# Router logits from the attention's own matmuls: centred gate weights carried with the values, and the pipeline's steps laid out anew

### What does this kernel compute?

```python
x: (32, 375, 128)                                     # 32 sequences, f32 all through
h = relu(three-token window of x @ w_tok + bias)      # (32, 373, 128)
n = layernorm(h)
scores = n @ W_qk @ n.T / sqrt(128) + 0.5 * (j - i), causal
h = h + softmax(scores) @ (n @ W_v.T + b_v)
n = layernorm(h)
affinity = softmax(n @ gate_weight, axis=-1)          # 16 experts
gating, index = top_k(affinity of one expert over the tokens of one sequence, 46)
y = gelu(n[index] @ w1[e] + b1[e]) @ w2[e] + b2[e]    # 16 experts, 46 tokens of each sequence
out = h + scatter_add(gating * y at index)
```

### What was edited?

Centred gate weights (gate_weight minus the mean of each column) are made once at the start, and their product with W_v, and with b_v. They stand beside W_v as 32 more columns: the value matmul then gives v, v times the gate weights, and xn times the gate weights. The weighted sum over tokens carries the first 16 of these along, so that the attention's part of the logits comes out of the same matmuls; the part of h itself is xn times the gate weights, divided by the first norm's rstd. VectorE adds the two and multiplies by the second norm's rstd, once for a group. The transposes of the second norm, their copy and the router matmuls are gone; the second norm's rows are still made, for the gather. More buffers hold v, h2 and the statistics, and every engine's step has a new order: gather for unit n stands with the attention of batch n + 11, the second FFN matmul with that of n + 13 or n + 14. In the new steps the attention of batch b is in step b + 24 on TensorE and VectorE and in step b + 22 on ScalarE.

In the diff the lines removed from ScalarE's and VectorE's steps are left out; the kernel above has them.

```diff
+    H2_BUFS = 4
+    MV_BUFS = 4
     X_BUFS = 3
     DELTA = 3
-    VCOL = D + 1
+    V_BUFS = 2 * G
+    PV_COLS = 1 + D + E
+    V_COLS = D + 2 * E
     SCALE = float(D) ** -0.5
     EPS = 1e-5
...
             def step(j):
-                load_tables(group_at(j + 44))
-                store_rows(j + 50)
-                next_x(j + 57)
-                store_slots(group_at(j + 47))
-                load_chosen(j + 40)
+                load_tables(group_at(j + 29))
+                store_rows(j + 33)
+                load_chosen(j + 24)
+                store_slots(group_at(j + 32))
+                next_x(j + 40)
 
             for j in STEPS:
                 step(j)
...
             def step(j):
-                scatter(j - 11, 1)
-                scatter(j - 10, 0)
+                scatter(j - 37, 0)
+                scatter(j - 37, 1)
...
+            def centre_gate():
+
+                pe.wait_ge(gate_loaded, 48)
+                pe.wait_ge(centring_ready, 1)
+                pe.wait_ge(vec_setup, 10)
+                mm(ps_y[:, 0:E], centring[:, :], w_gate_sb[:, :], start=True, stop=True).then_inc(gate_centred, 1)
+                pe.wait_ge(gate_copied, 1)
+                gate = w_all[:, D + E:D + 2 * E]
+                mm(ps_y[:, 0:E], w_v_sb[:, :], gate, start=True, stop=True)
+                mm(ps_y[0:BROWS, E:2 * E], b_v_sb[:, :].broadcast_to([P, BROWS]), gate, start=True, stop=True) \
+                    .then_inc(v_gate_done, 1)
+
...
             def project_v(b):
                 if not 0 <= b < B:
                     return
                 pe.wait_ge(xnT_copied, b + 1)
-                bank_free((xn2T_copied, b - 2, B),
-                          (attn_added, b - 1, B),
+                bank_free((attn_added, b - 1, B),
                           (v_copied, b - 1, B))
                 if b == 0:
-                    pe.wait_ge(attn_loaded, 48)
-                add_bias(ps_v, 1)
-                for tt in range(TILES):
-                    last = mm(ps_v[:, tt * P:(tt + 1) * P], xnT[b % 2][:, tt * P:(tt + 1) * P], w_v_sb[:, :],
+                    pe.wait_ge(attn_loaded, 32)
+                    pe.wait_ge(v_gate_copied, 1)
+                    pe.wait_ge(bias_ready, 2)
+                add_bias(ps_v, 1, V_COLS)
+                for tt in range(TILES):
+                    last = mm(ps_v[:, tt * V_COLS:(tt + 1) * V_COLS], xnT[b % 2][:, tt * P:(tt + 1) * P], w_all[:, :],
                               start=False, stop=True, skip_group_check=True)
                 last.then_inc(v_done, 1)
...
                     pe.wait_ge(pT_copied[part], b + 1)
                 pe.wait_ge(v_copied, b + 1)
                 bank_free((v_copied, b, B),
-                          (xn2T_copied, b - 2, B),
                           (attn_added, b - 1, B))
                 for tt in range(TILES):
                     for k in range(tt + 1):
-                        last = mm(ps_v[:, tt * VCOL:(tt + 1) * VCOL], probsT[b % 2][:, SO[tt] // P + k, :],
-                                  v[b % 2][:, k, :], start=(k == 0), stop=(k == tt))
+                        last = mm(ps_v[:, tt * PV_COLS:(tt + 1) * PV_COLS], probsT[b % 2][:, SO[tt] // P + k, :],
+                                  v[:, b % V_BUFS, k, 0:PV_COLS], start=(k == 0), stop=(k == tt))
                 last.then_inc(pv_done, 1)
 
-            def transpose_xn2(b):
-                if not 0 <= b < B:
-                    return
-                pe.wait_ge(xn2_ready, b + 1)
-                bank_free((attn_added, b + 1, B),
-                          (v_copied, b + 1, B),
-                          (xn2T_copied, b - 1, B))
-                for tt in range(TILES):
-                    last = tr(ps_v[:, tt * P:(tt + 1) * P], xn2[:, b // G % XN2_GROUPS, b % G, tt, :], ident[:, :])
-                last.then_inc(xn2_transposed, 1)
-
-            def route(b):
-                if not 0 <= b < B:
-                    return
-                pe.wait_ge(xn2T_copied, b + 1)
-                if (b - 1) % G == 0 and 0 < b - 1 <= B:
-                    pe.wait_ge(affT_copied, (b - 1) // G)
-                bank_free((relu_done, b + 5, B),
-                          (logits_kept, b - 1, B))
-                for tt in range(TILES):
-                    last = mm(ps_x[:, tt * E:(tt + 1) * E], xn2T[b % 2][:, tt * P:(tt + 1) * P],
-                              w_gate_sb[:, :], start=True, stop=True)
-                last.then_inc(logits_done, 1)
-
...
                 if not 0 <= n < UNITS:
                     return
                 pe.wait_ge(pick_ready, n + 1)
...
             def step(j):
-                transpose_xn(j + 1)
-                ffn2(j - 16, 0)
-                transpose_probs(j, 0)
-                transpose_xn2(j - 2)
-                transpose_probs(j, 1)
-                ffn1(j - 15, 1)
-                project_q(j + 1)
-                ffn1(j - 15, 0)
-                project_v(j)
-                route(j - 2)
-                scores(j + 1, 0)
-                transpose_tables(group_at(j - 8))
-                ffn2(j - 16, 1)
-                scores(j + 1, 1)
-                sum_values(j)
-                transpose_affinity(group_at(j - 3))
-                gather(j - 13, 0)
-                gather(j - 13, 1)
-                convolve(j + 4)
+                transpose_probs(j - 24, 0)
+                transpose_probs(j - 24, 1)
+                ffn1(j - 37, 0)
+                project_q(j - 23)
+                ffn1(j - 37, 1)
+                transpose_affinity(group_at(j - 26))
+                project_v(j - 24)
+                transpose_tables(group_at(j - 30))
+                ffn2(j - 38, 1)
+                scores(j - 23, 0)
+                scores(j - 23, 1)
+                sum_values(j - 24)
+                convolve(j - 20)
+                gather(j - 35, 0)
+                gather(j - 35, 1)
+                transpose_xn(j - 22)
+                ffn2(j - 37, 0)
 
             for j in STEPS:
...
-                if b >= 2:
-                    act.wait_ge(pv_done, b - 1)
-                else:
+                if b >= V_BUFS:
+                    act.wait_ge(pv_done, b - V_BUFS + 1)
+                    act.wait_ge(x_logits_ready, (b - V_BUFS) // G + 1)
+                elif b == 0:
                     act.wait_ge(vec_setup, 11)
-                A(v[b % 2][:, :, 0:D], ps_v[:, 0:SP].rearrange("p (t d) -> p t d", t=TILES), ACT.Copy).then_inc(v_copied, 1)
+                A(v[:, b % V_BUFS, :, 1:1 + V_COLS], ps_v[:, 0:TILES * V_COLS].rearrange("p (t d) -> p t d", t=TILES),
+                  ACT.Copy).then_inc(v_copied, 1)
...
+            act.wait_ge(gate_centred, 1)
+            A(w_all[:, D + E:D + 2 * E], ps_y[:, 0:E], ACT.Copy).then_inc(gate_copied, 1)
+
             def step(j):
+                exponents(j - 22, 0)
+                exponents(j - 22, 1)
+                copy_picked(j - 34, 1)
+                copy_xnT(j - 21)
+                relu(j - 19)
+                weigh(j - 36, 0)
+                bias(j - 35, 0)
+                copy_probs(j - 22, 0)
+                copy_q(j - 21)
+                square(j - 35, 0)
+                copy_probs(j - 22, 1)
+                copy_v(j - 22)
+                bias(j - 35, 1)
+                square(j - 35, 1)
+                tanh(j - 35, 0)
+                weigh(j - 36, 1)
+                normalise(j - 20)
+                tanh(j - 35, 1)
+                route_exp(group_at(j - 23))
+                copy_picked(j - 33, 0)
 
             for j in STEPS:
                 step(j)
...
                 last = V.memset(mv[i][:, :, :], 1.0)
+            V.memset(v[:, :, :, 0:1], 1.0)
+            last = V.memset(rstd_h2[:, :, :, :], 1.0)
             last.then_inc(vec_setup, 1)
             dve.wait_ge(pool_setup, 4)
             V.tensor_scalar(dist[:, :, :], dist[:, :, :], SLOPE, None, ALU.mult).then_inc(vec_setup, 1)
             V.tensor_copy(token_of_row[:, :], token_of_row_i[:, :]).then_inc(vec_setup, 1)
 
+            dve.wait_ge(v_gate_done, 1)
+            V.tensor_copy(bias_raw[:, D:D + E], ps_y[0:BROWS, E:2 * E]).then_inc(bias_split, 1)
+            V.tensor_copy(w_all[:, D:D + E], ps_y[:, 0:E]).then_inc(v_gate_copied, 1)
+            dve.wait_ge(bias_split, 5)
...
-                    ins = V.scalar_tensor_tensor(r[:, :], sq[:, :], 1.25 if n == 5 else 2.25, r[:, :],
-                                                 ALU.add, ALU.mult)
+                    if V_BUFS <= i < B:
+                        dve.wait_ge(xn_ready, i - V_BUFS + 1)
+                    for kept, b, cols in ((rstd_x, i, slice(0, TILES)), (rstd_h2, i - DELTA, slice(TILES, 2 * TILES))):
+                        if 0 <= b < B:
+                            ins = V.scalar_tensor_tensor(kept[:, b % V_BUFS, :, 0], sq[:, cols], 2.25, r[:, cols],
+                                                         ALU.add, ALU.mult)
                 ins.then_inc(rsqrt_vec, 1)
 
...
             def invert_sums(b):
```

(179 more changed lines are left out.)

168 lines of the change are left out of this document (43 added, 125 removed).

### What does the profiler show before the change?

How to read it: one execution, slowest core, us unless ns; L and a number is a source line. 1 busy time by engine, 2 the same in 40 slices (tenths; PEclk the granted TensorE clock), 3 DMA queues, 4 the chain that set the end, 5 groups by cost and what they waited for, 6 DMA issues and landing times.

```text
span 617.5 us, 11545 instructions
## 1 busy us (share of the span) xinstructions
PE 510.9 (83%) x3416; PEld 458.2 (74%) x3416; DVE 369.2 (60%) x1595; ACT 341.0 (55%) x869; POOL 302.3 (49%) x203
## 2 busy tenths in 40 slices
PE   4999999899999999999999999996866756764200
PEld 4789999779899999999989989994755546653200
DVE  5587778997667798666677977776622422231100
ACT  2566667465667666766776787574434435343300
POOL 2000000000056665666666666677757767677775
PEclk9999999999999999999999999999789888886755
DMA  6111221132245435454543365454444445333332
GB/s 219 30 52 51 51 52 51 26 107 76 63 68 79 75 39 115 81 80 73 82 77 55 31 125 69 77 80 54 76 59 53 59 56 75 30 33 33 30 32 24
DMA packets 63934, 40.07 MB, mean 65 GB/s; under 512 B 7083, under 2 KB 63617, under 8 KB 63617
## 3 DMA queue, kind: packets, MB, share of 16 engines
q0 software_dynamic: 26624, 12.07, 22.6%
q1 hardware_dynamic: 37249, 27.26, 16.4%
HBM read 20.86 MB, written 18.45 MB: 64 GB/s over the span
## 4 chain that ended last, share of the span: by engine, by line
PE 53%; POOL 17%; issue 13%; DMA 12%; DVE 2%; POOLq 1%; ACT 0%; SPq 0%; DVEq 0%
POOL out L338 17%; DMA out<-y,tab_idx 11%; PE bank L387 10%; PE bank L540 9%; PE bank L445 6%; PE bank L475 6%; PE bank L416 3%; PE bank L429 3%; PE bank L461 3%; PE bank L577 3%; PE bank L558 3%; PE bank L499 2%; PE bank L367 2%; PE bank L403 1%; PE bank L487 1%
## 5 line engine op out<-in xcount | busy, mean ns | idle before, releaser
L338 POOL DMA_INDIRECT out<-y,tab_idx x192 | 299.0, 1557 | 303.6 <-issue 219.6
L540 PE MATMUL bank<-pick,xn 128*128 128x184 f32 x768 | 138.9, 341 | 2.5 <-ACT u L713 2.3
L540 PEld LDWEIGHTS bank<-pick,xn 128*128 128x128 f32 x768 | 132.7, 207 | 3.9 <-issue 3.8
L739 ACT ACTIVATE y<-bank,tab_gate 128x128 f32<-128x128 f32 (+1 forms) x192 | 56.6, 365 | 116.5 <-DMA out<-y,tab_idx 102.1
L367 PE MATMUL bank<-bias_rows,chooser 96*128 96x384 bf16 x128 | 43.4, 339 | 69.5 <-ACT y L739 42.1
L1068 DVE SCALAR_TENSOR_TENSOR gelu_in<-u_sq,u 128x368 f32<-128x368 f32 x64 | 34.6, 540 | 102.7 <-ACT u_sq L720 102.7
L367 PEld LDWEIGHTS bank<-bias_rows,chooser 96*128 96x128 bf16 x128 | 12.6, 99 | 86.7 <-issue 61.9
L387 PEld LDWEIGHTS bank<-w_tok_sb,xT 128*128 128x128 f32 x576 | 70.5, 196 | 1.2 <-issue 0.2
L387 PE MATMUL bank<-w_tok_sb,xT 128*128 128x128 f32 x576 | 71.3, 279 | 0.0
L1077 DVE SCALAR_TENSOR_TENSOR hidT<-tanh_out,u 128x368 f32<-128x368 f32 x64 | 33.4, 536 | 50.8 <-ACT tanh_out L726 50.8
L577 PE MATMUL bank<-w_sb,hidT 128*128 128x128 f32 (+1 forms) x384 | 58.6, 293 | 0.0
(11 more groups left out here) (94 smaller groups left out, 768.0 us busy)
## 6 DMA issues: line engine op xcount, KB each, us to landing
chosen<-slots_scratch SPq DMA_DIRECT2D x32, 368.0 KB, 3.9
xT<-in_x SPq DMA_DIRECT2D x32, 187.5 KB, 2.4
out<-h SPq DMA_DIRECT2D x32, 128.0 KB
out<-y,tab_idx POOLq DMA_INDIRECT x192, 3.3
w_sb<-in_L_ffn_w SPq DMA_DIRECT2D x2, 1024.0 KB, 7.2
out<-h SPq DMA_DIRECT2D x32, 58.5 KB
slots_scratch<-slots SPq DMA_DIRECT2D x4, 69.0 KB, 2.2
w_tok_sb<-in_L_tok_weight SPq DMA_DIRECT2D x1, 192.0 KB, 2.4
```

The source lines that it names most:

```text
L338: pool.indirect_dma_start(out=out_rows, out_offset=bass.IndirectOffsetOnAxis(ap=tab_idx[group % 2][0:n, tt, expert:expert + 1], axis=0), i ...
L540: last = mm(ps_f[part][:, i * QUAD * CAP:(i + 1) * QUAD * CAP].rearrange("p (e s) -> p e s", e=QUAD), xn2[:, n // PAIRS % XN2_GROUPS, n % ...
L739: last = A(y[half][f % 2][0:n, tt, :], ps_y[0:n, tt * P:(tt + 1) * P], ACT.Copy, scale=tab_gate[group % 2][0:n, tt, expert:expert + 1])
```

### How long did it take before?

| | before |
|---|---|
| median of 3 runs | 617.93 us (617.84 to 620.4) |
| the profiled execution | 619.28 us, span 617.5 us, mean TensorE clock 0.929 |
| TensorE busy, share of the span | 510.9 us, 83% |
| VectorE busy | 369.2 us, 60% |
| ScalarE busy | 341.0 us, 55% |
| GpSimd busy (scatters) | 302.3 us, 49% |
| first scatter of 192, last scatter starts | 174.7 us, 610.7 us |
| chain of waits at 71.91 us: three transposes of the second norm (L487) | 0.33 us |
| chain of waits at 65.10 us: six value matmuls (L429) | 0.67 us |
| one of the top-k operations (L1022, L1024) | 541 ns, 540 ns |
| ScalarE's copy of the second norm's transposes (L684), 32 of them | 496 ns |

### Did it help?

The edit saved 3.5% of the run time.

| | before | after |
|---|---|---|
| median of 4 runs | 617.88 us (617.57 to 620.4) | 597.17 us (594.97 to 598.64) |
| ratio of the two | | 0.9653 (95% interval 0.9614 to 0.9693) |
| the profiled execution | 619.28 us, span 617.5 | 594.97 us, span 593.2 |
| first scatter, last scatter starts | 174.7, 610.7 us | 158.8, 586.5 us |
| last of the 32 convolutions starts | 349.7 us | 350.4 us |

The profiled execution of after was the fastest of its four, so its span shows 24.3 us where the medians differ by 20.7.

A forecast was written before the change was run, and what follows sets the result against it. TensorE was to bound the steps with attention and GpSimd's scatters the end. Terms of 32 + 22 - 17 - 8 - 1.5 gave 27.5 us off 617.9; with some stalls costing nothing, 588 us, range 574 to 603.

The forecast's parts named there:

- The price of the step: Steps with attention, on TensorE: net 0.7 us less per batch, attention alone 8.27 to 7.6 us, mixed 14.92 to 14.2.
- The length of the tail: GpSimd's scatters after attention ends: 16 units shrink to about 13.5, at 12.7 us a unit, saving 32 us.
- What lies ahead of the tail: Steps with attention: 22 us saved over 32 steps, less 17 for units moved ahead, 8 for stalls, 1.5 at the start.
- 8 us of stalls: Top-k mostly in one step, slots stored in the step whose gather needs them: 2 us lost for each of four groups.
- the sum: Whole kernel: 32 + 22 - 17 - 8 - 1.5 = 27.5 us off 617.9.
- stalls that cost nothing: Some forecast stalls fall where a wait costs nothing, so the time was put at 588 us.

### Why was the prediction right in its direction and 9 us too hopeful?

Forecast were 588 us (574 to 603) and faster; 597.2 was measured. In what follows a unit is the FFN of two experts for eight sequences, a step is one batch of attention, a mixed step has a unit's work as well, and the tail is all that lies behind the last of the 32 convolutions.

**The main cause.** The scatters start 16 us earlier (158.8 us instead of 174.7), because the FFN follows attention two steps closer, and it can do so because the expert lists of the first group are made 12.3 us earlier (116.8 instead of 129.1). With the FFN two steps later and all else kept, the first scatter was back at 175.0 us, although the lists were there at 117.2, and the kernel took 613.3 us instead of 597.2. With the FFN one step closer in the old kernel, whose lists came at 129.0 us as ever, the kernel took 618.8 us against 618.9: VectorE waited 24.0 us for the lists. So the early lists do not bring the scatters forward without the short lag, and one step of shorter lag did nothing without the early lists. Of the 12.3 us the timelines put 6.7 on the logits, which no longer go through normalise, transpose, copy and router matmul in the next step but wait only for the second norm's statistics; 4.2 on the softmax and its transposes, which follow in the same step; 2.1 on top-k put mostly into one step; the start 0.6 us later takes that much off. This split of the 12.3 us was read from traces, no run separated its parts.

**The other cause, which the first needs.** TensorE bounds the steps with attention, as forecast. With 0.90 us of the removed kind of work put back for each batch, the mixed step grew from 14.25 to 15.16 us, the first scatter moved from 158.8 to 170.2 us, and the kernel took 623.9 us, more than the 618.9 of the old one, though the lag was short; that kernel also pays for the wider matmuls. With the FFN two steps later, the removed work and the new order together left 1.1% or 6 to 7 us (613.3 against 618.9). The two shares depend on what is taken away first: without the shorter lag 16 us are lost, without the removed work 27, of a gain of 21. They are not parts of a sum.

**The price of the step.** The mixed step was forecast at 14.2 us and is 14.25. Attention alone was forecast at 7.6 and is 7.86. Two errors: the wider matmuls cost 0.33 us a batch (0.82 for 0.67, 1.48 for 1.34, and 0.20 for 0.16 in the bias matmul), not 0.2, because half of an f32 matmul's time had been left out as not going by columns. Six value matmuls 25% wider took 22% longer, so from 128 columns on nearly all of it goes by columns. The Trainium skill, TensorE: Matmul & The Clock Gate, "Step-by-step: what each phase is for", says that the next tile's weights load while this tile's matmul runs and that columns enter one per cycle. The trace agrees with the first: from 300 to 350 us weight loads were busy for 45.05 us and matmuls for all 50.00. It does not agree with the second for these f32 matmuls: at a granted clock of 1.00, which is 2.4 GHz, a recorded instruction of 384 columns took 0.325 us, 0.85 ns or two cycles a column. The other error is an idle 0.2 us: with no FFN work between them, the projection of q waits for ScalarE's copy (0.88 us against 0.65 in a mixed step). With work put back in that gap it took 0.65 again. The mixed step came out right with some luck, because its scores take 1.30 us instead of 1.40, which no term had.

**The length of the tail: the step that failed.** It was said that two and a half units leave the tail, at 12.7 us each: 32 us. The tail was 617.5 - 349.7 = 267.8 us in the old kernel and is 593.2 - 350.4 = 242.8 in the new one: 25 us less. The order moved by two steps, not two and a half: the first half's second FFN matmul stood near the head of step 16 and now stands at the very end of step 13, which is two steps and a little, and the second half's moved from step 16 to 14. What the tail loses is less still: when the last convolution starts 111 scatters are left instead of 121, ten fewer or 1.7 units. The old tail took 2.21 us a scatter, 13.3 a unit: ten of them are 22 us, and the other 3 are a slightly faster pace (2.19). The count was 2.5 where 1.7 came, the price 12.7 where 13.3 came.

**What lies ahead of the tail.** The forecast let each step save 0.7 us, 19.6 us for the 28 steps up to the last convolution, and set against it 17 us for two and a half units of TensorE work that move ahead, 8 us of stalls (2 for each of four groups, as a group's top-k comes in one lump on VectorE) and 1.5 us for the products of the gate weights at the start. By that the last convolution comes 7 us later. It came 0.7 us later, and every term was off. Ahead of it stand one more gather and two more units' FFN matmuls, 3.74 + 2.48 + 3.36 = 9.6 us and not 17, as the last convolution now stands ahead of its step's gather. The start was 2.7 us late by the fifth convolution (31.1 against 28.4), not 1.5. From the thirteenth convolution (93.9 and 94.0 us) to the seventeenth (131.7 and 136.6), where the first group's lists are made, the old kernel took 37.8 us, 4.7 above four steps of 8.27, and the new one 42.6, 7.4 above four steps of 7.86 and a gather: 2.7 us more. In the mixed stage a group made one step 14.6 us instead of 14.25, just as it had made one 15.2 instead of 14.92, so 8 us of stalls were forecast and about 3 came. And the steps saved 14.3 us: 2.6 from the fifth convolution to the thirteenth, 1.6 in the next four steps, 10.1 in the last fifteen. 2.7 + 2.7 + 9.6 - 14.3 is the 0.7.

**What became of the sum.** The terms added up to 27.5 us, and the profiles differ by 24.3. So near it came only because two misses are of opposite sign: the tail gave 25 us instead of 35 (32, and four steps at 0.7), and what lies ahead of it cost 0.7 instead of 7. That is luck. The other 6 of the 9 us have two sources: 2.4 us were taken off beyond the sum (617.9 - 27.5 is 590.4, not 588) for stalls that cost nothing, and 3.6 us are the distance from the two profiles to the measured medians. With nearly the same order another profile ended 3.5 us later than that of the new kernel; all of that was in the tail, where the granted clock was 0.78 instead of 0.82.

### What carries over to other kernels?

In a pipeline of two stages with different limits, ask first when the last stage can start: its first scatter, plus the whole train of them, is the end. A removed round trip between engines can be worth something twice, through the work that it saves and through the order that it allows, and the shorter lag gave nothing as long as the data that the later stage needs came at the old time. Count a lag by the place of an instruction within the step, not by the step's number, and the tail by what is left to do when the earlier stage ends.

### What did the runs show that was not expected?

Six recorded instructions of f32 matmuls with 128x128 weights took 0.58 us at 16 columns (0.097 us each), 0.67 at 128 columns (0.112) and 0.82 at 160 (0.137): from 16 to 128 columns the time hardly grows, from there on every column is paid. So router logits with 16 columns of their own cost nearly as much as a full tile. As extra columns of wider matmuls all of them cost 0.33 us, against 0.58 for the narrow ones and 0.33 for the transposes that these need.

In the tail of the changed kernel a unit took 13.0 to 13.4 us from 438.5 to 504.5 us, while chosen lists were still being loaded (the last load starts at 495.9 us), and 12.0 later. The loads alone do not explain it: in the kernel before, two units from 464.5 to 488.7 us took 12.1 us each with such loads at 469.6 and 481.8. The cause stays open.
